# Group statistics taken two chunks at a time in other slots, with two buffers for root and shift

### What is the reference?

```python
def _gn(v, G=32, eps=1e-05):
    g = v.reshape(B_, G, C_ // G, H_, W_)
    m = jnp.mean(g, axis=(2, 3, 4), keepdims=True)
    s = jnp.var(g, axis=(2, 3, 4), keepdims=True)
    return ((g - m) / jnp.sqrt(s + eps)).reshape(v.shape)

# in the conv layer, on the normed x:
s0, s1, s2 = jnp.split(x, NS, axis=1)
s1 = _dwconv(s1 + s0, dw_w0, dw_b0)
s2 = _dwconv(s2 + s1, dw_w1, dw_b1)
x = jnp.concatenate([s0, s1, s2], axis=1)

x = x + _L0_conv_ref(_gn(x), ...)
t = t + _L1_attn_ref(_ln_t(t), ...)
t = t + _L1_ffn_ref(_ln_t(t), ...)
```

### What does the change do?

The chunks of blocks 1 to 3 are taken two in a slot, in eleven slots (one in the last). For a block whose first tap is in slot f these are slots f-7 to f+3 instead of f-3 to f+17 of the block before's count of 28; in slots, block 1 takes them in -47 to -37 instead of -43 to -23, block 2 in -19 to -9 instead of -15 to 5, block 3 in 9 to 19 instead of 13 to 33. Here f is the first slot of the block before, -40, -12 and 16. The group operations follow in the next three slots, where the block before is still being normed; so root (`rstd`) and shift have two buffers each. The loads keep the ring of three and their place in SyncE's program.

```diff
-        rstd = sb(top, "rstd", [128, 3])
-        shift = sb(top, "shift", [128, 3])
+        rstd = [sb(top, f"rstd{i}", [128, 3]) for i in range(2)]
+        shift = [sb(top, f"shift{i}", [128, 3]) for i in range(2)]
...
-        SLOTS = range(-FIRST_CONV - 6, TT + LF)
+        SLOTS = range(-FIRST_CONV - 7, TT + LF)
...
-        STATS, GROUPS = -31, -10
+        STATS, GROUPS = -35, -24
+
+        def stats_at(s):
+
+            b, j = divmod(s + FIRST_CONV - STATS, BT)
+            if not 0 < b < BLOCKS or 2 * j >= 3 * TILES:
+                return []
+            return [3 * TILES * b + c for c in (2 * j, 2 * j + 1) if c < 3 * TILES]
...
-                    n, p = band_at(s - 1, STATS)
-                    if n is not None and n >= TILES and 3 * n + p + SXR < 3 * BANDS:
-                        sp.wait_ge(st_ok, 3 * n + p + 1)
-                        load_stats(3 * n + p + SXR)
+                    for k in stats_at(s - 1):
+                        if k + SXR < 3 * BANDS:
+                            sp.wait_ge(st_ok, k + 1)
+                            load_stats(k + SXR)
...
-                        wait_n(pool, normed[2], TILES * b)
-                        tt(rstd[:, :], gvar[:, :], const("minus_half")[:, 0:3], ALU.pow).then_inc(g_pow, 1)
+                        wait_n(pool, normed[2], TILES * (b - 1))
+                        tt(rstd[b % 2][:, :], gvar[:, :], const("minus_half")[:, 0:3], ALU.pow).then_inc(g_pow, 1)
...
                         ac(s0[:, n % S0R, :], xb[:, n % XBR, 0, :], ACT.Identity,
-                           bias=shift[:, 0:1], scale=rstd[:, 0:1]).then_inc(normed[0], 1)
+                           bias=shift[b % 2][:, 0:1], scale=rstd[b % 2][:, 0:1]).then_inc(normed[0], 1)
...
                         dve.wait_ge(g_pow, b + 1)
-                        wait_n(dve, normed[2], TILES * b)
-                        end(stt(shift[:, :], gm[:, :, 0], -1.0, rstd[:, :], ALU.mult, ALU.mult))
+                        wait_n(dve, normed[2], TILES * (b - 1))
+                        end(stt(shift[b % 2][:, :], gm[:, :, 0], -1.0, rstd[b % 2][:, :], ALU.mult, ALU.mult))
...
-                    n, p = band_at(s, STATS)
-                    if n is not None and n >= TILES:
-                        k = 3 * n + p
+                    for k in stats_at(s):
+                        n, p = divmod(k, 3)
                         dve.wait_ge(sx_in[k % SXR], 64 * uses(k - 3 * TILES, SXR))
```

More of the change, by code:

```diff
@@ L320, in _ @@
                 pool.wait_ge(g_dve, g_at("var"))
-                nc.gpsimd.tensor_tensor(rstd[:, :], gvar[:, :], const("minus_half")[:, 0:3], ALU.pow).then_inc(g_pow, 1)
+                nc.gpsimd.tensor_tensor(rstd[0][:, :], gvar[:, :], const("minus_half")[:, 0:3], ALU.pow).then_inc(g_pow, 1)
             @block.scalar
@@ L502, in _ @@
                 dve.wait_ge(g_pow, 1)
-                group("shift", stt(shift[:, :], gm[:, :, 0], -1.0, rstd[:, :], ALU.mult, ALU.mult))
+                group("shift", stt(shift[0][:, :], gm[:, :, 0], -1.0, rstd[0][:, :], ALU.mult, ALU.mult))
 def phase2(nc, v):
@@ L907, in _ @@
                         ac(rows(pad[0], t), as_rows(xb[:, n % XBR, 1, :]), ACT.Identity,
-                           bias=shift[:, 1:2], scale=rstd[:, 1:2]).then_inc(normed[1], 1)
+                           bias=shift[b % 2][:, 1:2], scale=rstd[b % 2][:, 1:2]).then_inc(normed[1], 1)
                     if p == 1:
@@ L912, in _ @@
                         ac(rows(pad[1], t), as_rows(xb[:, n % XBR, 2, :]), ACT.Identity,
-                           bias=shift[:, 2:3], scale=rstd[:, 2:3]).then_inc(normed[2], 1)
+                           bias=shift[b % 2][:, 2:3], scale=rstd[b % 2][:, 2:3]).then_inc(normed[2], 1)
                     if has(s - 1):
```

### Where does the old version spend its time?

The page is one execution under the profiler, slowest core; times in us unless marked ns, Lnnn a source line. Parts: engine busy times, 40 slices in busy tenths (PEclk is TensorE's granted clock), DMA queues, the critical chain, the costliest instruction groups (busy, mean ns, idle before and its releaser), DMA issues. The chain is left out here.

```text
span 2357.8 us, 38981 instructions
## 1 busy us (share of the span) xinstructions
PE 2080.4 (88%) x12012; PEld 1343.0 (57%) x12012; DVE 1693.4 (72%) x3131; ACT 1314.9 (56%) x1713; POOL 1474.7 (63%) x1195
## 2 busy tenths in 40 slices
PE   3275488999998999999999999999879999999984
PEld 2033355666665666666666666666546566666642
DVE  4684877677988767888765655654426679999988
ACT  0112245666655666665566666665503677777784
POOL 1354466767775767887765555544426788898952
PEclk9987599999999999999999999999959999999997
DMA  5555431133332223222111111111021112333335
GB/s 124 124 147 131 117 75 46 39 99 82 100 84 56 59 59 81 72 65 61 45 53 45 45 46 46 40 31 32 20 80 51 37 36 77 105 106 105 93 99 176
DMA packets 119523, 176.01 MB, mean 75 GB/s; under 512 B 25621, under 2 KB 118682, under 8 KB 118938
## 3 DMA queue, kind: packets, MB, share of 16 engines
q1 hardware_dynamic: 119322, 173.53, 27.2%
HBM read 116.24 MB, written 57.19 MB: 74 GB/s over the span
## 5 line engine op out<-in xcount | busy, mean ns | idle before, releaser
L1019 DVE SCALAR_TENSOR_TENSOR cv<-pad,taps,cv 128x448 f32<-128x448 f32 x392 | 306.0, 807 | 2.2
L1270 PE MATMUL hid_ps<-mid_y,up 98*128 98x448 f32 x672 | 287.1, 564 | 21.3 <-DVE mid_y L1062 19.1
L797 POOL TENSOR_TENSOR root<-var,consts 112x4 f32<-112x4 f32 x112 | 137.4, 1227 | 230.0 <-DVE var L1081 229.9
L1369 PE MATMUL yz_ps<-h,down 128*97 128x448 f32 x672 | 271.8, 540 | 0.0
L801 POOL TENSOR_TENSOR lo<-sq,hi 97x448 bf16<-97x448 f32 x112 | 115.8, 1034 | 170.5 <-ACT hi L879 170.5
L1160 PEld LDWEIGHTS x_ps<-consts,root 112*97 112x97 f32 x1344 | 167.4, 166 | 88.2 <-issue 62.2
L918 ACT ACTIVATE sq<-x 97x448 f32<-97x448 f32 x112 | 64.6, 577 | 262.7 <-DVE x L1127 262.7
L868 ACT ACTIVATE h<-hid_ps 128x1344 f32<-128x1344 f32 x112 | 144.6, 1291 | 118.5 <-PE hid_ps L1270 117.8
L1160 PE MATMUL x_ps<-consts,root 112*97 112x112 f32 x1344 | 192.8, 266 | 13.7 <-POOL root L815 9.4
L1516 POOL TENSOR_SCALAR g_h_cut<-g_h 128x448 f32<-128x448 f32 x105 | 145.0, 1381 | 86.1 <-ACT g_h L1558 83.5
L1526 POOL TENSOR_TENSOR g_root<-g_var,consts 112x4 f32<-112x4 f32 x105 | 191.3, 1822 | 2.7 <-DVE g_var L1600 2.6
(11 more groups left out here) (261 smaller groups left out, 5518.5 us busy)
## 6 DMA issues: line engine op xcount, KB each, us to landing
xb<-in_x SPq DMA_DIRECT2D x112, 168.0 KB, 3.5
xc<-conv_stream SPq DMA_DIRECT2D x112, 168.0 KB
xin<-in_x SPq DMA_DIRECT2D x112, 168.0 KB
ffn_stream<-x SPq DMA_DIRECT2D x105, 168.0 KB
g_x<-ffn_stream SPq DMA_DIRECT2D x105, 168.0 KB
g_xf<-ffn_stream SPq DMA_DIRECT2D x105, 168.0 KB, 2.7
out<-g_o SPq DMA_DIRECT2D x105, 168.0 KB, 2.5
sx<-in_x SPq DMA_DIRECT2D x252, 56.0 KB, 2.0
```

The lines of the kernel that those rows point to most:

```text
L1019: ins = stt(o, src, taps[:, k, at_:at_ + 1], o, ALU.mult, ALU.add)
L1270: last = mm(hid_ps[:, m, 0:T], up[:, 128 * m:128 * m + 128], y2[0:CX, :], start=True, stop=True)
L1369: last = mm(y_ps[0:CM, 0:T], down[:, m, :], h[:, m, :], start=(m == 0), stop=(m == HB - 1))
```

### What were the times without the change?

| what | value |
|---|---|
| time, median of 3 runs | 2363.99 us (2362.68 to 2368.26) |
| profiled execution: time, span | 2359.69 us, 2357.8 us |
| TensorE matmul busy | 2080.4 us (88%) |
| VectorE busy | 1693.4 us (72%) |
| GpSimd busy | 1474.7 us (63%) |
| ScalarE busy | 1314.9 us (56%) |
| DMA, mean over the span | 75 GB/s |

### What was expected?

TensorE was taken to set the pace in slots with tiles, SyncE's load issues in slots below 0. The terms +8 +8 -5 -3, taken as +8 to +11 us, gave 2374 us; range 2360 to 2389 us.

### What happened to the run time?

Run time went up by 0.98%.

| | before | after |
|---|---|---|
| time, median | 2363.34 us (2357.34 to 2368.26, 4 runs) | 2387.64 us (2385.43 to 2397.70, 4 runs) |
| ratio to before | | 1.0098, 95% interval 1.0065 to 1.0131 |
| span of the profiled execution | 2357.8 us | 2387.1 us |

The change makes the kernel slower by 24.3 us. Single executions of one kernel differ with TensorE's granted clock (the kernel before took 2357.5 us at 0.955 and 2383.8 us at 0.944 beside the experiments), so places are compared by traces, stretch by stretch, as well as by times.

A forecast was written before the change was run, and what follows sets the result against it.

The forecast's parts named there:

- First tap, forecast +24 us: Slots below 0: with 14 chunks ahead instead of three, the first tap starts at about 107.5 us, not 83.36 us.
- Given back after it (a wait for a chunk and 14 statistics), forecast 16 us: Slots after the first tap: a 7.22 us chunk wait and 14 statistics of 0.63 us, 9 us, are saved.
- the strongest counter-case: Slots below 0: TensorE's convolution sets the pace and absorbs a late first tap; time 2360 us, no chance of its own.
- Block 2's chunks, forecast +8 us: Before block 1's taps: eleven chunks not loaded ahead cost 20 us of issues, partly hidden by VectorE's idle 11.90 us; +8 us.
- Eight slots that lose a statistic, forecast -5 us: Slots following block 2's chunks: eight of them lose one statistic each, saving 5 us.
- Slots with tiles, where 18 statistics left VectorE, forecast -3 us: Six-tap slots: 18 statistics of blocks 2 and 3 leave, but only TensorE's idle 3 us in 50 come back.

### Why the prediction had the direction right and the size too small

The main cause: in the changed kernel the loads of the statistics' chunks stand in SyncE's queue in front of VectorE's first taps, twice, and come no faster than SyncE issues them, 1.86 us a chunk where a statistic takes 0.63 us. With half of each chunk's issues given to ScalarE and nothing else changed the kernel took 2367.42 us instead of 2387.64 us, 1.0016 of the kernel before (0.9975 to 1.0057). By the traces that gave back 21.4 of the 30.7 us by which the changed kernel was late at slot 0; a further 4.4 us lay in one slot at a lower clock of TensorE, which is not shown to follow from the loads. The forecast was 2374 us, by +8, +8, -5 and -3 us, taken as +8 to +11 us; measured were +24.3 us, at the upper end of the range of 2360 to 2389 us.

The steps are judged at events of the traces. The first tap is VectorE's first instruction of block 0's convolutions; a band is one run of 18 matmuls of TensorE in block 0's second convolution; a slot from -12 on is marked by VectorE's write of its tile (yT). A delay is how much later an event comes than in the kernel before.

**First tap, forecast +24 us: right.** Fourteen chunks stand ahead of it instead of three; counted by issues of 0.455 us it was to start at 107.5 us, and it started at 108.42 us instead of 83.36 us, +25.1 us. With block 1's statistics and group operations put back to their old slots it started at 83.35 us.

**Given back after it (a wait for a chunk and 14 statistics), forecast 16 us: near in size, not in place.** At TensorE's first band the delay was still 25.6 us, at the sixth 11.8 us, so 13.8 us came back between those two. TensorE's bands stood 10.1 to 10.3 us apart in the middle (152.14, 162.39, 172.49, 182.64 us), where they had been 12 to 16 us apart; from 140 to 186 us VectorE had neither statistics nor group operations between its taps. So the strongest counter-case, that TensorE's convolution absorbs a late tap, held for half of the delay.

**Block 2's chunks, forecast +8 us: too small by half.** From the sixth band to slot -12 the delay grew from 11.8 to 27.4 us, by 15.6 us. The forecast named stores that wait for TensorE's convolution between the issues, but gave them no price: it set VectorE's idle 11.90 us against 20 us of issues alone. SyncE takes its queue in order: two stores of convolution outputs stood ahead, one of them waiting 2.1 us for TensorE, and the next chunk was issued at 192.16 us though three buffers had been read by 188.1 us; further stores stood between the rest. No run took the stores away by themselves. With block 1's part put back, so that the first tap was on time, slot -12 was still 16.9 us late.

**Eight slots that lose a statistic, forecast -5 us: wrong.** Here the term itself fails. From slot -12 to slot 0 the delay grew by 3.3 us: VectorE waited 2.55 us for a chunk ahead of slot -10, and 1.8 us net came between slots -8 and -4, where block 2's group operations now stand (with block 2's part put back to its old slots there was no such growth). In the kernel before (timeline of VectorE), the statistic lay in a wait:

```profile
240.00 0.62 DVE L1117 BATCH_NORM_STATS2 stats<-sx 128x6 f32<-128x448 f32 x1
241.22 0.56 DVE L1137 TENSOR_TENSOR yT<-yz_ps,root 112x388 f32<-112x388 f32 x1 [0.60 <-POOL root L811]
```

In the changed kernel the same place is:

```profile
271.50 0.17 DVE L1111 TENSOR_SCALAR var<-var 112x4 f32<-112x4 f32 x1
272.79 0.56 DVE L1143 TENSOR_TENSOR yT<-yz_ps,root 112x388 f32<-112x388 f32 x1 [1.12 <-POOL root L818]
```

VectorE waits there for GpSimd's root, 0.60 us behind the statistic and 1.12 us without it. Though VectorE was busy 39.45 of 50 us there (200 to 250 us of the kernel before), the statistic was free: the slot up to this yT took 6.97 us before and 6.96 us after, and the four slots ending at 0 took 33.87 us in both.

**Slots with tiles, where 18 statistics left VectorE, forecast -3 us: none.** The delay was 30.7 us at slot 0 and 30.9 us at slot 43. What moved there are the group operations, which were not in the sum. Block 2's left slot 7, which took 20.5 us before and 13.7 us after, and 20.9 us with block 2's part alone put back. Block 3's went from slots 34 and 35 to slots 20 to 23, where the delay rose by 13.1 us, and was back by slot 36. The timeline of the changed kernel shows their price in a full slot:

```profile
593.65 2.41 DVE L1045 TENSOR_TENSOR msq<-mv 128x3 f32<-128x3 f32 x1
...
596.09 1.05 DVE L1047 TENSOR_TENSOR mv<-mv,msq 128x3 f32<-128x3 f32 x1
...
598.45 4.85 PE L1276 MATMUL hid_ps<-mid_y,up 98*128 98x448 f32 x6 [3.84 <-DVE mid_y L1069]
...
609.68 0.16 DVE L1050 COPY gm<-sm_ps 128x6 f32<-128x6 f32 x1 [2.03 <-PE sm_ps L1339]
```

Two operations on three numbers a partition hold VectorE for 3.5 us, where the same two of block 1 took 0.32 us at 132.93 us. Each ends within 0.05 us of a GpSimd instruction, here as in slot 34 of the kernel before (2.41 and 1.05 us there too); that GpSimd holds them up isn't shown. TensorE waits 3.84 us for VectorE, and its next six matmuls take 4.85 us at a granted clock of 0.50 (1.2 GHz), where they take 2.52 us at 1.00 a slot later; from 598.45 to 609.68 us the clock was 0.58. A further 4.4 us went in slot 2, where TensorE had a low clock for longer: the same 54 matmuls took 14.3 us of slot at a clock of 0.88 before and 18.6 us at 0.63 after. With block 1's part put back, and with the issues shared, that slot took 14.2 us at 0.88, so this isn't shown to be a cost of the change. Windows from it (granted clock behind the busy times), before:

```profile
310.00:320.00 10.00, 9.42 (x49) 5.53 (x47) 7.53 (x15) 2.71 (x4) 6.98 (x6) 0.88 0.01 2
```

After:

```profile
340.00:350.00 10.00, 9.45 (x36) 5.87 (x37) 5.23 (x7) 1.79 (x2) 6.82 (x6) 0.59 0.02 5
```

That, 1.0 us in slot 1 and the 6.8 us won in slot 7 nearly cancel.

So the two delays ahead of the tiles had the right mechanism, the second with half its size, and the last two gains, -5 and -3 us, don't exist. That the range still held the time owes something to its width. With the issues shared between two engines the change still gains nothing that was measured.

What stays open: with block 3 alone changed the kernel took 2393.17 us, 1.0084 of before, with TensorE at a mean clock of 0.94 in most executions; a link of that to the change wasn't settled. Neither a deeper ring of chunks nor another order of loads and stores in SyncE's queue was tried.

### What carries over to other kernels?

Moving work to a slot where its engine is idle moves its loads too: count what the issuing queue must get through before the first instruction that waits behind them, at its price per issue and in its order, with the stores that stand there waiting. Before counting a removed instruction as a gain, look at the next bracket on its engine: where the next one waits for another engine anyway, the removed one was free.

### What did the runs show of the hardware?

- One issue took SyncE 0.455 us (twelve in 5.46 us), so the four DMAs of a chunk, 56 KB each, took 1.82 us to issue, nearly three times the 0.63 us in which VectorE reads the chunk.
- One DMA of four images instead of four DMAs was slower, not faster: chunks 2.24 us apart instead of 1.86 us, and 20.4 us more in time. The Trainium skill, "DMA: Bandwidth & Descriptors", section "Rules for kernel authors", advises merging many small transfers into one; for this copy, whose slowest dimension is the four images, the measurement goes the other way, and decides.
- The Trainium skill, "DMA: Bandwidth & Descriptors", section "Rules for kernel authors", says that spreading DMAs over issuing engines saves issue time only and brings no bandwidth. The trace agrees on the issue time: shared between SyncE and ScalarE, the chunks came 1.0 to 1.2 us apart instead of 1.86 us.
- After a wait of 3.84 us TensorE's next six matmuls took 4.85 us at a granted clock of 0.50 (1.2 GHz); a slot later they took 2.52 us at 1.00.
- Two VectorE operations on 128x3 took 0.16 us each in one place and 2.41 and 1.05 us in another, where each ended within 0.05 us of a GpSimd instruction.
